# Reordering the work between the matrix products of a graph-attention chunk loop

## What was changed

On TensorE, in the body of `step`: the product of the decays goes from column 7 to 1, the move of the last chunk's sums from 10 to 2, the tails stay at column 3, the carries go from 8 to 5, the masks from 0 to 6 and are those of chunk t + 2 in place of t + 1, the transposes of the values' tile from 0 to 6, the projection of the keys from 2 to 8, the transposes of the mix from 5 to 6. Extra windows (chunks whose edges span more than one window of 128 nodes) are taken between columns 4 and 5 in place of ahead of the step. On ScalarE the masks of chunk t + 2 and their copy now stand ahead of the evacuations, key copy and exponentials. On VectorE the one-hot is built two chunks ahead, and it and `add_window` follow the scans in place of standing one before and one behind them.

```diff
--- before.py
+++ after.py
@@ -641,7 +641,7 @@
 
         PREP = 12
         MAIN_INIT = 8 + SLOTS
-        MOVE_AT = 10
+        MOVE_AT, TAILS_AT, EXTRAS_AT, CARRIES_AT, MASKS_AT, KEYS_AT = 2, 3, 4, 5, 6, 8
         gathered = [sem(f"gathered{u}") for u in range(SLOTS)]
         er_in = [sem(f"er_in{u}") for u in range(SLOTS)]
         prep, er_seen = sem("prep"), sem("er_seen")
@@ -903,7 +903,7 @@
                         with dve.Fori(1, n + 1) as w:
                             x = before + w
                             at = nc.s_assert_within(b + w, 1, NODE_TILES - 1, skip_runtime_bounds_check_because="a window starts at or below its last edge's node")
-                            one_hot((u + 1) % SLOTS, t, w, (u + 1) % SLOTS, extra_ready)
+                            one_hot((u + 2) % SLOTS, t, w, (u + 2) % SLOTS, extra_ready)
                             dve.wait_ge(extra_psum, x)
                             dve.tensor_copy(extra_sums, psum[:, MORE, 0:ROW]).then_inc(extra_copied, 1)
                             for j in range(2):
@@ -937,24 +937,26 @@
                     dve.tensor_tensor(flat_dots, flat_dots, psum[:, TAILS, :], ALU.add).then_inc(dots_added, 1)
 
                 one_hot(0, 0, 0, 0)
+                one_hot(1, 1, 0, 1)
                 front(0, 0, 0)
                 across(0, 0)
                 numerators(0, 0)
 
                 def body(t, i, u, phase, more):
                     k = i * 2 + u - 1
-                    add_extras(t, u)
                     if more:
-                        one_hot((u + 1) % SLOTS, t + 1, 0, (u + 1) % SLOTS)
                         front(t + 1, i + (u + 1) // SLOTS, (u + 1) % SLOTS)
                         across(t + 1, (u + 1) % SLOTS)
+                    add_window(t - 1, (u - 1) % SLOTS)
+                    add_extras(t, u)
+                    if more and (u < SLOTS - 2 or not isinstance(t, int)):
+                        one_hot((u + 2) % SLOTS, t + 2, 0, (u + 2) % SLOTS)
                     if phase == "kv" and u:
                         kv_variance(k, u - 1)
                     if more:
                         numerators(t + 1, (u + 1) % SLOTS, lambda: get_factor(t, u))
                     else:
                         get_factor(t, u)
-                    add_window(t - 1, (u - 1) % SLOTS)
                     if phase == "kv" and u:
                         kv_scale(k, u - 1)
                     if phase == "kv" and u != 1:
@@ -1029,6 +1031,7 @@
                 open_masks(0)
                 masks(1, 1)
                 exponentials(0, 0)
+                open_masks(1)
 
                 def body(t, i, u, phase, more):
                     k = i * 2 + u
@@ -1038,8 +1041,9 @@
                         norm(k, k, u)
                     for n, tile, z in pair:
                         norm(n, tile, z)
-                    if more:
-                        open_masks(t + 1)
+                    if ahead:
+                        masks(t + 2, (u + 2) % SLOTS)
+                        open_masks(t + 2)
                     if phase == "kv" and u < 2:
                         evacuate(k, k + 1, u, VALUES, 0)
                         act.wait_ge(keys_psum, k + 1)
@@ -1053,8 +1057,6 @@
                         evacuate(n, pair[-1][0] + 1, z, KEYS, z * DIM)
                     if more:
                         exponentials(t + 1, (u + 1) % SLOTS)
-                    if ahead:
-                        masks(t + 2, (u + 2) % SLOTS)
                     if phase == "kv" and u:
                         act.wait_ge(var_ready, 3 * (k - 1) + 3)
                         nc.scalar.activation(rk[:], kv_prod[:], ACT.Sqrt).then_inc(stdb_ready, 1)
@@ -1137,9 +1139,8 @@
                         with pe.Fori(1, n + 1) as w:
                             x = before + w
                             pe.wait_ge(extra_ready, x)
-                            pe.wait_ge(prep, PREP * t + PREP)
                             for c in range(CHUNK_COLS):
-                                last = nc.tensor.matmul(psum[:, MORE, 0:ROW], onehot[:, (u + 1) % SLOTS, c], rows[:, u, c],
+                                last = nc.tensor.matmul(psum[:, MORE, 0:ROW], onehot[:, (u + 2) % SLOTS, c], rows[:, u, c],
                                                         start=(c == 0), stop=(c == CHUNK_COLS - 1))
                             last.then_inc(extra_psum, 1)
                             pe.wait_ge(extra_copied, x)
@@ -1157,6 +1158,7 @@
                 mask_tails(0, 0)
                 tails(0)
                 carries(0, 0)
+                mask_tails(1, 1)
                 pe.wait_ge(centred, 6)
 
                 def transposes(n, z, bank, at):
@@ -1168,6 +1170,7 @@
                 def body(t, i, u, phase, more):
 
                     k = i * 2 + u
+                    ahead = more and (u < SLOTS - 2 or not isinstance(t, int))
                     pair = list(mix_tiles(i, u)) if phase == "mix" else []
 
                     def mix():
@@ -1190,35 +1193,37 @@
                         last.then_inc(signal, 1)
 
                     def between_products(c):
-                        if c == 7:
+                        if c == 1:
                             nc.tensor.matmul(psum[:, SMALL, 16:16 + HEADS], ones_b[:], decay[:, u],
                                              start=True, stop=True).then_inc(decay_psum, 1)
                         if c == MOVE_AT:
                             move(t - 1, (u - 1) % SLOTS)
 
-                        if more and c == 0:
+                        if more and c == TAILS_AT:
                             if phase == "kv" and u != 2:
 
                                 pe.wait_ge(dots_added, i * 2 + u + 1)
-                            mask_tails(t + 1, (u + 1) % SLOTS)
-                        if more and c == 3:
                             tails(t + 1)
-                        if c == 0 and phase == "kv" and u < 2:
+                        if c == MASKS_AT and ahead:
+                            mask_tails(t + 2, (u + 2) % SLOTS)
+                        if c == MASKS_AT and phase == "kv" and u < 2:
                             transposes(k, u, VALUES, 0)
-                        if c == 2 and phase == "kv" and u < 2:
+                        if c == KEYS_AT and phase == "kv" and u < 2:
                             pe.wait_ge(xtb_ready, k + 1)
                             project(u, 1, KEYS, keys_psum)
-                        if c == 5:
+                        if c == CARRIES_AT + 1:
                             for n, z in pair:
                                 transposes(n + NODE_TILES, z, KEYS, z * DIM)
-                        if more and c == 8:
+                        if c == EXTRAS_AT:
+                            extra_windows(t, u)
+                        if more and c == CARRIES_AT:
                             carries(t + 1, (u + 1) % SLOTS)
                         if c == CHUNK_COLS - 4 and phase == "kv" and u != 1:
+                            pe.wait_ge(masks_copied, t + 3)
                             products(i * 2 + u // 2, 1 - u // 2)
                         if c == CHUNK_COLS - 2:
                             mix()
 
-                    extra_windows(t, u)
                     step(t, u, between_products)
                     if phase == "kv" and u < 2:
                         project(u, 2, VALUES, values_psum)
```

## The program it belongs to

```python
feat_all = jnp.einsum('ni,rhid->rnhd', inputs, conv_weights)      # 8 relations, 4 heads, 64 each
feat_src_e = feat_all[edge_type, edge_src]
feat_dst_e = feat_all[edge_type, edge_dst]
el = jnp.sum(feat_src_e * attn_l[edge_type], axis=-1)
er = jnp.sum(feat_dst_e * attn_r[edge_type], axis=-1)
e = jax.nn.leaky_relu(el + er, negative_slope=LEAKY_SLOPE)
m = jax.ops.segment_max(e, edge_dst, num_segments=N_NODES)
ex = jnp.exp(e - m[edge_dst])
denom = jax.ops.segment_sum(ex, edge_dst, num_segments=N_NODES)
alpha = ex / denom[edge_dst]
h = jax.ops.segment_sum(alpha[..., None] * feat_src_e, edge_dst, num_segments=N_NODES)
...
qkv = x @ w_qkv                                                   # the linear attention
k = _inst_norm(k)
v = _inst_norm(v)
dots = jnp.einsum('bhnd,bhne->bhde', k, v)
out = jnp.einsum('bhnd,bhde->bhne', q, dots) * (1.0 / n)
```

## Baseline

| | |
|---|---|
| median of 3 runs | 1792.23 us (1785.66 to 1792.58) |
| the profiled execution | 1790.57 us, span 1788.5 us, granted clock 0.885 |
| busy in the span | PE 76%, DVE 64%, POOL 58%, ACT 29% |
| first and last gather issued | 283.3 and 1539.3 us |
| first and last column of `step` | 338.8 and 1566.3 us |
| one row scaling, L858 | 4194 ns, 63 times |
| one one-hot, L867 | 2218 ns, 63 times |

### Its profile

How to read it: one execution, slowest core, us unless ns; L and a number is a source line. 1 busy time by engine, 2 the same in 40 slices (tenths; PEclk the granted TensorE clock), 3 DMA queues, 4 the chain that set the end, 5 groups by cost and what they waited for, 6 DMA issues and landing times. The chain is left out here.

```text
span 1788.5 us, 21667 instructions
## 1 busy us (share of the span) xinstructions
PE 1363.4 (76%) x5656; PEld 972.7 (54%) x5657; DVE 1153.4 (64%) x2651; ACT 510.7 (29%) x1265; POOL 1039.6 (58%) x1085
## 2 busy tenths in 40 slices
PE   6999990478877877788778777877887778804897
PEld 4888880345544555455445444545555555603675
DVE  8556999767666665676667666665666656587311
ACT  2653440233223232322233223222212212121321
POOL 3434005576677676776777677676677777300751
PEclk9999995689888898998889888898989889856999
DMA  9975665343334333433343334333344444110320
GB/s 353 414 257 219 253 267 187 83 108 99 101 101 109 99 103 99 108 102 98 104 107 103 101 103 107 100 103 95 89 108 107 109 107 108 32 53 0 88 71 17
DMA packets 82088, 222.35 MB, mean 124 GB/s; under 512 B 34309, under 2 KB 41625, under 8 KB 76209
## 3 DMA queue, kind: packets, MB, share of 16 engines
q0 software_dynamic: 50240, 134.39, 27.8%
q1 hardware_dynamic: 27122, 52.76, 8.8%
q10 hardware_dynamic: 4608, 34.08, 4.7%
HBM read 165.03 MB, written 56.14 MB: 124 GB/s over the span
## 5 line engine op out<-in xcount | busy, mean ns | idle before, releaser
L760 POOL DMA_INDIRECT rows_mem<-features,feat_idx x945 | 900.2, 953 | 479.1 <-issue 282.9
L1118 PE MATMUL psum<-rows_mem,work 128*128 128x260 f32 x1890 | 593.6, 444 | 48.4 <-DVE rows_mem L858 46.2
L1118 PEld LDWEIGHTS psum<-rows_mem,work 128*128 128x128 f32 x1890 | 378.0, 216 | 172.4 <-DVE rows_mem L858 76.8
L858 DVE TENSOR_TENSOR rows_mem<-rows_mem,psum 128x3900 f32<-128x3900 f32 x63 | 264.2, 4194 | 0.0
L613 PE MATMUL psum<-rows_mem 128*128 128x260 f32 x960 | 223.2, 388 | 5.7 <-ACT rows_mem L515 5.2
L867 DVE SCALAR_TENSOR_TENSOR work<-psum,block_base,dst_f 128x1920 f32<-128x1920 f32 x63 | 139.7, 2218 | 113.2 <-issue 112.8
L613 PEld LDWEIGHTS psum<-rows_mem 128*128 128x128 f32 x960 | 180.7, 192 | 32.9 <-ACT rows_mem L515 5.9
L1095 PE MATMUL psum<-wide,max_f 128*4 128x128 f32 x126 | 27.9, 309 | 153.9 <-DVE max_b L821 153.3
L838 DVE TENSOR_TENSOR reach_f<-first_run,psum 128x60 f32<-128x60 f32 (+1 forms) x63 | 13.7, 217 | 199.9 <-PE psum L1102 199.9
L1188 PE MATMUL psum<-work,misc 128*128 128x512 f32 x240 | 122.9, 638 | 0.0
L1019 ACT ACTIVATE psum<-arg 128x64 f32<-128x64 f32 x63 | 14.3, 228 | 345.1 <-DVE arg L853 345.1
(11 more groups left out here) (280 smaller groups left out, 2004.5 us busy)
## 6 DMA issues: line engine op xcount, KB each, us to landing
features<-rows_mem ACTq DMA_DIRECT2D x30, 1040.0 KB, 5.9
heads_of_runs<-work SPq DMA_DIRECT2D x1, 15120.0 KB, 73.8
work<-heads_of_runs SPq DMA_DIRECT2D x9, 1680.0 KB, 9.1
rows_mem<-features,feat_idx POOLq DMA_INDIRECT x945, 2.8
x_res<-in_x SPq DMA_DIRECT2D x1, 3072.0 KB, 13.4
out<-x_res SPq DMA_DIRECT2D x2, 1280.0 KB
acc<-in_edges SPq DMA_DIRECT2D x1, 2362.5 KB, 50.2
rows_mem<-in_conv ACTq DMA_DIRECT2D x2, 1040.0 KB, 7.7
```

Of the source, the lines that this page charges most:

```text
L760: pool.indirect_dma_start(out=rows[0:real, u, c], out_offset=None, in_=features, in_offset=bass.IndirectOffsetOnAxis(ap=feat_idx[0:real, n ...
L858: dve.tensor_tensor(row4, row4, hc(ex).rearrange("p h c -> p c h").unsqueeze(3).to_broadcast([P, CHUNK_COLS, HEADS, HEAD_COLS]), ALU.mult) ...
L1118: last = nc.tensor.matmul(psum[:, SUMS + u, 0:ROW], onehot[:, u, c], rows[:, u, c], start=(c == 0), stop=(c == CHUNK_COLS - 1))
```

## Forecast, written ahead of the run

The prediction took POOL's gathers as the bound, with a floor of 1733 us. About 40 us of first-loop waits plus 11 us at the pause, less 1 us, made 50 us: 1742 us, range 1729 to 1779.

## On the chip

| | before | after |
|---|---|---|
| median time | 1790.05 us (1785.66 to 1792.58, 4 runs) | 1819.82 us (1816.96 to 1823.28, 4 runs) |
| span of the profiled execution | 1788.5 us | 1821.2 us |
| GpSimd waits for a free slot | 73.8 us | 112.2 us |
| last gather issued | 1539.3 us | 1573.4 us |

The account below looks back on a forecast made before the run.

Parts of the forecast that it names:

- The gathers are the floor: Gathers on POOL: they alone need 1183.1 us, 18.8 us a chunk; the change can win only POOL's 73.8 us of waits.
- The 14 waits of the first loop: POOL's waits for a slot, about one of 3.3 us a trip: about 40 of 46.1 us go.
- the pause between the loops: POOL's wait while the dense attention's products are turned into one matrix: 11 of 13.4 us go.
- The wait for the carries: DVE's stand of 3.1 us a chunk: most of one such wait, 3 us or 9 us a trip, leaves the path.
- a net 4 us or more a trip: First loop, gain after what is given back: just enough to reach the pace of the gathers.
- The window sums and the one-hot are what holds the scans back: On DVE, window sums and the 2.2 us one-hot precede the scans, so PE waits 3.4 us a chunk for them.
- The later keys cost 1 to 2 us a chunk: First loop: keys from column 2 to 8, copied by ACT before the exponentials; charged 1 to 2 us a chunk.
- The way to the other side: Late keys, squares and a table load before ACT's exponentials: 0.5 us net over 45 chunks, about 1815 us; chance of slower 0.11.

## Looking back

### Why the prediction was wrong

The forecast was 1742 us, the measurement 1819.8 us against 1790.0 us before. **The main cause in the kernel as measured is ScalarE's copy of the keys, which after the change stands behind TensorE's column 8 and ahead of the squares and exponentials of the next chunk.** With that copy alone moved behind the exponentials the kernel took 1795.7 us, so 24 of the 30 to 33 us came back. The second part is VectorE's one-hot, which the change put behind the scans. With it put back ahead of the front as well the kernel took 1768.5 us, 19 us less than the kernel before, with all of TensorE's new order kept. The two are coupled: with the one-hot put back and the keys left late the kernel took 1836.9 us, 17 us more than the change. (In the last two runs one small memset was added ahead of the loop, which keeps the pause told of next as it is in the change; without that memset they took 1740.3 and 1749.6 us.)

Which of the two weighs more hangs on the pause of about 6 us that VectorE makes once a trip in both kernels. One memset less ahead of the loop takes it away; then the kernel before took 1745.5 us and the kernel after 1768.3 us. Without the pause VectorE's wait for the exponentials is at its old 0.9 us a trip and its wait for the tails at 11.4 us. Putting the one-hot back alone then gave 1749.6 us, 19 of the 23 us, and moving the key copy too gave 1740.3 us. So there the one-hot's place is the main cause; the key copy moved alone was not run without the pause.

Point by point:

- *The gathers are the floor (1183 us of issuing, 56.3 us a trip of three chunks), and only GpSimd's waits can be won.* Right. The three kernels that took 1740 to 1750 us ran at 56.6 to 56.7 us a trip, with 25.7 to 30.4 us of waiting left. The 14 waits of the first loop grew from 46.1 to 83.6 us, and that is the loss. But the forecast also let 11 of the 13.4 us at the pause between the loops go, without a reason; 13.1 us stayed there, and 9.6 to 15.0 us in these three kernels.
- *The wait for the carries, 3 us a chunk or 9 us a trip, leaves the cycle, and a net 4 us or more a trip is won.* This step failed. The wait itself did vanish (8.7 to 0 us a trip), but VectorE waited elsewhere: 4.8 us more for the tails, 2.6 us more of "issue", 2.5 us for the exponentials, 1.4 us for the squares, 11.3 us in all, so 2.6 us a trip was lost. (The forecast's own numbers, 9 us less 3 to 6 us, gave 3 to 6 us and not "4 or more".) One-hot and window sums had filled the time in which TensorE works towards the tails; the change put them behind the scans, where nothing has to be waited for. A wait that is read at one place was counted as won without asking what VectorE would do at the next place where it meets TensorE.
- *The window sums and the one-hot are what holds the scans back.* Only half seen. TensorE can't take the tails earlier either: after a wait of 5.0 us for the scaled rows its first four products took 2.10 us, where four later ones of the same chunk took 1.14 us at full clock, and the tails came 5.2 us after its start, VectorE's maxima 2.1 us after it. With the tails moved to column 1 VectorE waited for the move of the sums in their place, and the time stayed at 1821.4 us.
- *The later keys cost 1 to 2 us a chunk.* The size was right as far as waits go (3.9 us a trip, 1.3 us a chunk). What was missed is how it couples: TensorE takes the keys behind the tails, and the tails wait for VectorE's front, so whatever delays the front delays the keys and through them the exponentials. With the one-hot ahead of the front and the keys left late, the kernel was slower still, 1836.9 us; moving the key copy was then worth 68 us in place of 24.
- *The way to the other side, late keys in front of the exponentials that lengthen each chunk by more than the 3 us won, some 1815 us; a chance of 0.11.* Moving the key copy shows that this was at work, and nearly its time came. Its sum did not: the waits behind the keys cost 1.3 us a chunk, less than the 3 us, and the tails and "issue" made up the rest, so that the nearness of the time is in part luck. The 3 us won and the 1 to 2 us charged were both taken from averages, and their difference decided the sign.
- *The pause of 6 us on VectorE once a trip* was not in the forecast at all. It is in both kernels, and without it the change still costs 23 us, so it is not the reason for the difference; but it costs more than the change does (42 us in the kernel before, 52 us in the kernel after), and without it the kernel before already reaches the gathers' pace at 1745.5 us, which is most of the gain that was forecast.

What stays open: with the key copy alone moved the kernel is still 9 us slower than before, and no run splits these between the tails and the "issue" ahead of the one-hot, which grew from 0.4 to 1.1 us a chunk where it no longer stands behind the 4.2 us row scaling. It wasn't tried to move the keys back to column 2, since in the change ScalarE waits for the masks of column 6 ahead of the evacuation that the keys need.

### What to carry to other kernels

When work is moved from the front of a wait to behind it, look at what that work was hiding, not only at the wait it stood before: draw up the slowest engine's waits of one whole trip, before and after, until they add up to the difference. An operation that an in-order engine does on the side (here a copy of keys) must not stand ahead of the one that the cycle waits for; put it behind. Before reordering anything, look for an idle time of "issue" that comes once a trip: here a one-instruction edit was worth 42 us, more than the reordering lost.

### What the runs showed of the hardware

VectorE stood still for about 6 us at the head of each trip of a loop of 264 or 265 instructions (71.6 us in twelve trips of the kernel after, 6.3 us the longest). All six kernels whose loop ended at instruction 907 of its program (counted from 0) had it, with 100 or 101 packets in the instruction queue. All four whose loop ended one earlier did not, with 30 or 31 packets. A single memset more or less ahead of the loop turned it on (1749.6 to 1836.9 us, and 1740.3 to 1768.5 us) and off (1819.8 to 1768.3, and 1787.8 to 1745.5 us). Packets here are of 8 KB (0.82 MB in 100). The 70 packets more are five for each of the 14 returns to the loop's start in its 15 trips. The pause cost between 28 us and 87 us, depending on the kernel that had it.

The Trainium skill, "Runtime: NRT & Kernel Launch", section "Instruction fetch mechanics", says that a taken branch whose target is not in the engine's current window of instructions makes it fetch the page before it can go on. The runs agree in that packets and pause come and go together; that it is this window which the last instruction overruns was not shown, only that pause and packets follow its position in all ten kernels.

TensorE's granted clock in the twelve trips was 0.83 in the kernel after and 0.88 before, and 0.89 in the kernel before without the pause. In one chunk of the kernel after it was 0.50 when TensorE took up the scaled rows after 5.0 us of waiting (934.5 to 936.6 us), and four products took 2.10 us; from 940.2 us on it was 1.00, and four products took 1.14 us. These are the two levels of 1.2 and 2.4 GHz.
